# Image keys computed with the image prompt as the stationary operand, then transposed back, and one V projection moved ahead of the first scores

## The chip, the cores and the metric

The kernel runs on one core of one Trainium2 chip. The metric is the device time of one execution in microseconds, taken as the median over repeated executions. A profile of one execution is taken by the hardware profiler. In it TensorE is called PE (matmuls) and PEld (the loads of its stationary operand), VectorE is DVE, ScalarE is ACT, GpSimd is POOL and SyncE, which issues all transfers of this kernel, is SP.

## The reference, cut to what matters

A cross attention with 20 heads of 16 columns for 8 batches of 256 queries. Each batch has 112 text tokens and 8 image tokens; text and image tokens have key and value weights of their own, and two separate softmaxes are added.

```python
text = encoder_hidden_states[:, :end_pos]        # (8, 112, 512)
ip_h = encoder_hidden_states[:, end_pos:]        # (8, 8, 512)
q = _split_heads(hidden_states @ w_q, HEADS)     # (8, 256, 320) @ (320, 320)
k = _split_heads(text @ w_k, HEADS)              # w_k is (512, 320)
v = _split_heads(text @ w_v, HEADS)
out_text = _merge_heads(_sdpa(q, k, v))
k_ip = _split_heads(ip_h @ w_k_ip, HEADS)        # 64 token rows in all
v_ip = _split_heads(ip_h @ w_v_ip, HEADS)
out_ip = _merge_heads(_sdpa(q, k_ip, v_ip, mask=mask_ip))
out = (out_text + out_ip) @ w_out + b_out + residual
```

## The kernel before, in words

Everything is float32 kept exact by splitting: an operand is written as a high part (rounded to the matmul's float32r, by ACT: `split`, `high_...`) and a low part (the rest, by DVE or POOL: `low_...`), and a product is three matmuls, high x high, high x low and low x high (`three`, line 416). A semaphore counts each of these steps. Each engine runs its own hand-written list in order, so an instruction that waits holds up everything behind it on its engine.

The part ahead of the loop over batches (`every_step`) is what the change touches. On PE it is, in order: `project_k(0)`, the text keys of batches 0 to 3, 36 matmuls over the four 128-row chunks of the context; `image_keys()`, the keys of the 64 image tokens of all batches; `project_q(0)`, the queries of batch 0, 24 matmuls; `project_k(1)`, the text keys of batches 4 to 7; `image_values()`; `project_v(0)`, the values of batch 0, 12 matmuls (called V0 below); two score tiles `score_a(0, 0, n)` of batch 0; `project_q(1)`; then the other eight score tiles with V1 to V4 between them, the transposition of the maxima, and V5 to V7. A score tile is two matmuls, and DVE reads it with a maximum and an addition (`read_a`). There are two score banks, so tile n waits until tile n - 2 has been read (`a_free`, `a_used`). V5 to V7 end the part, and step 0 of the loop waits until ACT has copied V7.

In `image_keys` of before the weight `wkip` (128 x 128 blocks) is stationary and the 64 columns of the image prompt `cip` move, so 3 column blocks x 4 chunks x 3 products are 36 matmuls, and keys come out as needed: column on the partition, token along the row, 64 columns of each block in one PSUM bank, `ip_key_bank`.

What waits for the image keys. ACT copies their high part (`high_image_keys`, three copies) and DVE takes the low part (`low_image_keys`); both are in order with other work. On DVE the split of the second half of the context (`split(K_SPLIT - 1)`, rows `ctx_hl<-raw,ctx_hl` of 128 x 1792) stands right behind `low_image_keys`, and `project_k(1)` on PE waits for that split. On SP `store_keys(0)` waits for both parts of the image keys and of batches 0 to 3 (`kh_done` 4, `kl_done` 4), writes them to DRAM (`k_dram`), and the loads of keys and queries of batch 0 (`keys`, `queries`) follow; the first score tile waits for these.

```python
            low_image_keys()                 # DVE, behind low_keys of half 0
            split(K_SPLIT - 1)               # its result lets project_k(1) start
```

The constants `con` (128 rows) hold a few grid columns, an identity matrix and the columns for sums. Two transfers bring them: columns 0 to `SMALL` early (`grid_in`), the rest after the weights (`con_in`).

Of the kernel before, what the change touches and what calls it, by code (L numbers as in the profile page):

```python
# [27 lines left out]
P = 128  # L28
B, S, D, C = 8, 256, 320, 512
H, DH = 20, 16  # L30
TEXT, IP = 112, 8
# [5 lines left out]
CC = C // P  # L37
XC = 3
DP = XC * P
# [11 lines left out]
SECOND = YG + QT  # L51
LOWER = SECOND + 1
SHIFT_ROWS = LOWER + 1
SMALL = SHIFT_ROWS + 2
IDENT = SMALL
SUM_COLS = IDENT + P
BLOCK = SUM_COLS + 3 * 32
CONSTS = BLOCK + DP

# [30 lines left out]
def build(nc, xT, x, ctxT, ctx_ipT, bbox, wq, wk, wv, wk_ip, wv_ip, w_out, b_out, consts, out):  # L90
    ctx = ExitStack()
    with ctx:
        def sb(name, shape, dt=F32):
            return ctx.enter_context(nc.sbuf_tensor(name, shape, dt))

        def sem(name):
            return ctx.enter_context(nc.semaphore(name))
# [66 lines left out]
        pip = sb("pip", [P, XC, S], F32R)  # L164
        vipn = sb("vipn", [B * IP, DP])
        vm = sb("vm", [P, DP])
        vr = [sb(f"vr{k}", [P, DP]) for k in range(2)]
        vip_h, vip_l = (sb(n, [P, DP], F32R) for n in ("vip_h", "vip_l"))
        on_h, on_l = (ctx_hl[:, 1, n * XC * S:(n + 1) * XC * S].rearrange("p (c n) -> p c n", c=XC) for n in range(2))
# [4 lines left out]
        a_bank = bank[0:2]  # L174
        max_bank = a_bank[0]
        ip_key_bank = bank[5]
        b_bank = bank[2:4]
        oz_bank = bank[4:6]
        spare = bank[6:8]
# [12 lines left out]
        ctx_in = sem("ctx_in")  # L192
        zeroed, ones_set, mask_ready, mask_step = (sem(n) for n in ("zeroed", "ones_set", "mask_ready", "mask_step"))
        k_ready, kh_done, kl_done, k_stored = (sem(n) for n in ("k_ready", "kh_done", "kl_done", "k_stored"))
        vipn_ready, vipn_done, vipn_stored = (sem(n) for n in ("vipn_ready", "vipn_done", "vipn_stored"))

        xh_done, xl_done = sem("xh_done"), sem("xl_done")
# [218 lines left out]
        def _(pe):  # L416
            def three(out_ap, products, start=True, stop=True):

                for n, (lhsT, rhs) in enumerate(products):
                    mm = pe.matmul(out_ap, lhsT, rhs, start=start and n == 0, stop=stop and n == len(products) - 1)  # L420
                return mm

            def image_keys():
                pe.wait_ge(high, KIP_SPLIT)
                pe.wait_ge(low, KIP_SPLIT)
                for m in range(XC):
                    mm = three(ip_key_bank[:, 64 * m:64 * m + 64],
                               [(w[:, j, m * P:(m + 1) * P], t[:, j, 0:B * IP]) for j in range(CC)
                                for w, t in ((wkip_h, cip_h), (wkip_h, cip_l), (wkip_l, cip_h))])
                mm.then_inc(k_ready, 1)  # L430


            def project_k(half):

# [35 lines left out]
            def project_v(b):  # L470

                if b >= 4:
                    pe.wait_ge(va_done, b - 3)
                n = slice(b * TEXT, (b + 1) * TEXT)
                three(v_bank[b % 4][0:TEXT, 0:D],
                      [(t[:, j, n], w[:, j, :]) for j in range(CC)
                       for t, w in ((ctx_h, wv_h), (ctx_h, wv_l), (ctx_l, wv_h))]).then_inc(va_ready, 1)
# [20 lines left out]
            def score_a(c, k, n):  # L498
                a_free(c, n)
                mul_a(k, n)  # L500
# [215 lines left out]
            pe.wait_ge(high, Q_SPLIT)  # L716
            pe.wait_ge(low, Q_SPLIT)
            project_q(0)
            pe.wait_ge(high, K_SPLIT)
            pe.wait_ge(low, K_SPLIT)  # L720
            pe.wait_ge(kl_done, 4)
# [4 lines left out]
            pe.wait_ge(wv_low, 1)  # L726
            pe.wait_ge(kl_done, 7)
            project_v(0)
            score_a(0, 0, 0)
            score_a(0, 0, 1)  # L730
            pe.wait_ge(vipn_done, 1)
            project_q(1)
            for n in range(2, 2 * GROUPS):
                score_a(0, 0, n)
                if n % 2 and n < 9:
                    project_v((n - 1) // 2)
            project_v(4)
            pe.wait_ge(ql_done, 4)
            transpose_max(0)
# [11 lines left out]
        def _(act):  # L751
# [188 lines left out]

            for m in range(XC):
                high_keys(m, 0)
            split(K_SPLIT - 1)
            high_image_keys()
            late_split(0)
# [404 lines left out]
```

## Time and profile before

| | |
|---|---|
| median of 3 runs | 203.29 us (202.69 to 207.42) |
| profiled execution, its own time | 203.91 us |
| its span, first to last instruction | 202.1 us |
| PE busy | 180.4 us (89%), 1608 matmuls |
| DVE busy | 148.8 us (74%) |
| ACT busy | 129.5 us (64%) |
| POOL busy | 104.7 us (52%) |
| chain that ended last, by engine | PE 50%, DVE 15%, ACT 10%, SP's queue 9%, DMA 8%, issue 5% |

The timeline lists instructions by start time, with neighbours of one kind merged: start, length, engine, line, operation, result<-operands, stationary x partitions for matmuls, count, and in brackets how long the engine had stood idle and what ended it. A matmul's length includes the way through the array, so back to back matmuls start closer together than they are long. The chain that ended last is followed back from the last instruction; "issue" in it is time in which nothing that the profile shows was waited for.

### The profile page before, as it was taken

The numbers are of one execution on the slowest core, as the hardware profiler recorded it, in microseconds if no ns is written. First come the engines' busy times: TensorE is split into PE (matmuls) and PEld (weight loads), VectorE is DVE, ScalarE is ACT, GpSimd is POOL, SyncE is SP. The second block draws the span as 40 slices with busy tenths as digits, with TensorE's granted clock in tenths as the row PEclk, the third lists the DMA queues.
The fourth block names the chain that finished last, engine by engine and source line by source line (L and its number), as shares of the span: only waits on it lengthen the run. The fifth ranks groups of instructions, "written<-read, shape, count | busy, mean of one in ns | idle before, by whom it ended". The sixth has DMA issues, their size and how long they took to land.

```text
span 202.1 us, 4663 instructions
## 1 busy us (share of the span) xinstructions
PE 180.4 (89%) x1608; PEld 146.2 (72%) x1608; DVE 148.8 (74%) x355; ACT 129.5 (64%) x298; POOL 104.7 (52%) x107
## 2 busy tenths in 40 slices
PE   0899998999799899999999999999999978998973
PEld 0799897999786486869686767767695846766642
DVE  1758908476757879887969777798779799778672
ACT  4576825133369669847873885699377749849750
POOL 7013195305345578738665764687385556638030
PEclk9999999999999999999999999999999999999999
DMA  6999967899963854767747797628656772220211
GB/s 159 380 398 395 374 213 173 214 312 259 229 202 105 175 138 133 226 145 202 253 113 168 210 286 172 203 88 256 153 163 188 208 158 74 65 76 0 68 65 65
DMA packets 35814, 37.72 MB, mean 187 GB/s; under 512 B 11216, under 2 KB 34000, under 8 KB 35792
## 3 DMA queue, kind: packets, MB, share of 16 engines
q1 hardware_dynamic: 35792, 37.44, 64.3%
q8 instruction: 13, 0.21, 0.5%
q14 instruction: 9, 0.07, 0.1%
HBM read 25.63 MB, written 11.47 MB: 184 GB/s over the span
## 4 chain that ended last, share of the span: by engine, by line
PE 50%; DVE 15%; ACT 10%; SPq 9%; DMA 8%; issue 5%; POOL 1%; DVEq 0%; POOLq 0%; ACTq 0%
PE bank L420 28%; PE bank L492 6%; PE bank L570 6%; PE bank L584 5%; SPq L298 5%; DVE negmax L1048 5%; ACT raw L827 4%; PE bank L525 3%; DMA k_dram<-late 2%; DMA x_raw<-xT 2%; DMA qs<-q_dram 2%; DVE late L1122 2%; SPq L316 2%; ACT log_z L869 2%; DVE late L1088 2%
## 5 line engine op out<-in xcount | busy, mean ns | idle before, releaser
L1048 DVE TENSOR_REDUCE negmax<-bank 128x4 f32<-128x448 f32 x80 | 49.9, 624 | 19.9 <-PE bank L492 19.3
L827 ACT ACTIVATE raw<-bank 112x512 f32<-112x512 f32 x80 | 46.4, 599 | 2.9 <-PE bank L525 1.5
L1210 POOL TENSOR_TENSOR x_l<-x_raw,x_h 128x768 fp32r<-128x768 f32 x8 | 15.4, 1920 | 17.0 <-ACT x_h L764 17.0
L1261 POOL TENSOR_TENSOR late<-late 128x256 f32<-128x256 f32 x20 | 14.7, 734 | 17.0 <-DVE late L1097 17.0
L420 PE MATMUL bank<-ctx_hl,key_w 128*128 128x448 f32 x72 | 17.9, 414 | 5.9 <-DVE ctx_hl L974 5.7
L570 PE MATMUL bank<-raw,v 112*32 112x256 f32 x320 | 22.0, 385 | 1.2 <-DVE late L1097 0.4
L584 PE MATMUL bank<-raw,con 112*32 112x256 f32 x320 | 22.1, 382 | 0.0
L1210 POOL TENSOR_TENSOR ctx_hl<-late,ctx_hl 128x256 fp32r<-128x256 f32 x20 | 14.7, 736 | 13.8 <-ACT ctx_hl L854 10.3
L420 PEld LDWEIGHTS bank<-ctx_hl,key_w 128*128 128x128 f32 x72 | 15.7, 221 | 7.5 <-ACT ctx_hl L759 5.7
L420 PE MATMUL bank<-wo_h,ctx_hl 128*128 128x320 f32 x80 | 19.9, 318 | 1.0 <-DVE ctx_hl L974 1.0
L492 PE MATMUL bank<-key_w 96*128 96x240 f32 x80 | 17.0, 304 | 3.8 <-DVE ips L1051 1.4
L869 ACT ACTIVATE log_z<-bank 128x256 f32<-128x256 f32 x24 | 9.2, 385 | 16.9 <-PE bank L584 16.7
L492 PE MATMUL bank<-ks,qs 96*128 96x240 f32 x80 | 16.1, 299 | 3.5 <-DVE ips L1051 1.4
L420 PE MATMUL bank<-x_l,wq_h 128*128 128x256 f32 x72 | 18.9, 278 | 0.0
L492 PEld LDWEIGHTS bank<-key_w 96*128 96x128 f32 x80 | 11.7, 188 | 9.7 <-DVE ips L1051 5.3
L492 PEld LDWEIGHTS bank<-ks,qs 96*128 96x128 f32 x80 | 11.6, 188 | 8.0 <-DVE ips L1051 4.1
L525 PE MATMUL bank<-qs,ks 100*112 100x256 f32 x80 | 15.9, 284 | 1.6 <-DMA qs<-shift 1.1
L525 PE MATMUL bank<-key_w 100*112 100x256 f32 x80 | 15.5, 286 | 0.0
L570 PEld LDWEIGHTS bank<-raw,v 112*32 112x32 f32 x320 | 8.2, 109 | 10.0 <-issue 5.5
L1252 POOL TENSOR_TENSOR xb<-late,bias 128x640 f32<-128x640 f32 x8 | 12.6, 1575 | 5.4 <-DVE late L1122 5.4
L420 PEld LDWEIGHTS bank<-wo_h,ctx_hl 128*128 128x128 f32 x80 | 13.7, 188 | 2.2 <-issue 2.1
L420 PE MATMUL bank<-wv_h,ctx_hl 128*112 128x320 f32 x64 | 15.1, 310 | 0.0
(103 smaller groups left out, 460.1 us busy)
## 6 DMA issues: line engine op xcount, KB each, us to landing
x_raw<-xT SPq DMA_DIRECT2D x8, 384.0 KB, 4.3
q_dram<-q_h SPq DMA_DIRECT2D x8, 384.0 KB, 3.8
q_dram<-q_l SPq DMA_DIRECT2D x8, 384.0 KB, 3.8
late<-x SPq DMA_DIRECT2D x8, 320.0 KB, 3.2
out<-late SPq DMA_DIRECT2D x8, 320.0 KB, 2.5
qs<-q_dram SPq DMA_DIRECT2D x12, 192.0 KB, 3.5
k_dram<-late SPq DMA_DIRECT2D x4, 480.0 KB, 4.3
key_w<-q_dram SPq DMA_DIRECT2D x9, 192.0 KB, 3.3
```

Source lines behind the costliest of these rows:

```text
L298: sp.dma_start(ks[k][r:r + DH, pairs, ab, :].bitcast(F32), k_dram[blk % 2, pairs, ab, :, c, :].rearrange("p d n -> d p n")).then_inc(ks_in ...
L420: mm = pe.matmul(out_ap, lhsT, rhs, start=start and n == 0, stop=stop and n == len(products) - 1)
L492: mm = pe.matmul(a_bank[n % 2][:, 2 * KEYS * p:2 * KEYS * (p + 1)], qs[k][0:STACK, 2 * g + p, t * P:(t + 1) * P], ks[k][0:STACK, 2 * g + p ...
L525: mm = pe.matmul(banks[p % len(banks)][0:TEXT, S * ab:S * ab + S], ks[k][0:STACK + SHIFT, p, ab, 0:TEXT], qs[k][0:STACK + SHIFT, p, :], st ...
L570: mm = pe.matmul(oz_bank[(k + c) % 2][32 * j:32 * j + 32, 0:S], v[k][:, 2 * p + ab, :], probs[:, p, S * ab:S * ab + S], start=n < 4, stop= ...
L584: mm = pe.matmul(sums(b, k, c)[32 * j:32 * j + 32, :], con[0:TEXT, SUM_COLS + 32 * cols:SUM_COLS + 32 * cols + 32], probs[:, p, S * ab:S * ...
L827: nc.scalar.activation(probs[:, p, :], b_banks(b)[p % len(b_banks(b))][0:TEXT, :], ACT.Exp, scale=SCALE).then_inc(p_done, 1)
L869: nc.scalar.activation(log_z[:, turn, :], sums(b, k, c), ACT.Ln).then_inc(log_done, 1)
L1048: nc.vector.tensor_reduce(negmax[:, t, :, 2 * g:2 * g + 2].rearrange("p a q -> p q a"), s[:, :, 0:TEXT].rearrange("p (q a) n -> p q a n", ...
L1210: sub = lambda o, a, b: nc.gpsimd.tensor_tensor(o, a, b, ALU.subtract)
L1252: nc.gpsimd.tensor_tensor(xb[:], x_res[:], bias[:].unsqueeze(1).to_broadcast([P, QT, D]), ALU.add).then_inc(xb_done, 1)
L1261: nc.gpsimd.tensor_tensor(on[:, c, :], ot[:, c, :], oi[:, c, :], ALU.add).then_inc(on_done, 1)
```

## The change

`image_keys` now takes the image prompt as the stationary operand (64 columns) and lets the 384 columns of the key weights move: 4 chunks x 3 products, 12 matmuls, with the 64 token rows on the partitions, in bank 3. ACT copies these rows as they are to SBUF (`ip_rows`, in a buffer that is used later for the image values), and three transpositions on PE, behind `project_q(0)`, put them back into the form of before in `ip_key_bank`. They multiply by the identity, which is why `IDENT` moves to the early part of `con` (135 columns instead of 7). In the score part, V1 stands ahead of the first two score tiles; V2 and V3 follow tiles 3 and 5, and V4 still follows tile 9.

```diff
-SMALL = SHIFT_ROWS + 2
-IDENT = SMALL
-SUM_COLS = IDENT + P
+IDENT = SHIFT_ROWS + 2
+SMALL = IDENT + P
+SUM_COLS = SMALL
...
+        ip_rows = vm[0:B * IP]
+        ip_rows_bank = bank[3]
...
             def image_keys():
                 pe.wait_ge(high, KIP_SPLIT)
                 pe.wait_ge(low, KIP_SPLIT)
+                three(ip_rows_bank[0:B * IP, 0:DP],
+                      [(t[:, j, 0:B * IP], w[:, j, :]) for j in range(CC)
+                       for t, w in ((cip_h, wkip_h), (cip_l, wkip_h), (cip_h, wkip_l))]).then_inc(ip_rows_ready, 1)
+
+            def transpose_image_keys():
+                pe.wait_ge(ip_rows_done, 1)
+                pe.wait_ge(grid_in, 16)
                 for m in range(XC):
-                    mm = three(ip_key_bank[:, 64 * m:64 * m + 64],
-                               [(w[:, j, m * P:(m + 1) * P], t[:, j, 0:B * IP]) for j in range(CC)
-                                for w, t in ((wkip_h, cip_h), (wkip_h, cip_l), (wkip_l, cip_h))])
+                    mm = pe.transpose(ip_key_bank[:, 64 * m:64 * m + 64], ip_rows[:, m * P:(m + 1) * P],
+                                      ident[0:B * IP, 0:B * IP])
                 mm.then_inc(k_ready, 1)
...
             project_q(0)
+            transpose_image_keys()
...
             project_v(0)
+            project_v(1)
             score_a(0, 0, 0)
             score_a(0, 0, 1)
...
-                if n % 2 and n < 9:
-                    project_v((n - 1) // 2)
+                if n in (3, 5):
+                    project_v((n + 1) // 2)
...
             for m in range(XC):
                 high_keys(m, 0)
+            act.wait_ge(ip_rows_ready, 1)
+            copy(ip_rows, ip_rows_bank[0:B * IP, 0:DP]).then_inc(ip_rows_done, 1)
             split(K_SPLIT - 1)
             high_image_keys()
```

Two places show how instructions move. A row is a line of code, an operation, result<-operands, the result's size, what it waits for, and a count.

On PE, between the queries of batch 0 (`x_l,wq_l` ends them) and the text keys of batches 4 to 7 (`ctx_hl,key_w`), there stands before:

```order
L420 MATMUL bank<-x_l,wq_h 128x256
L420 MATMUL bank<-x_l,wq_l 128x256
L420 MATMUL bank<-ctx_hl,key_w 128x448 [waits kl_done,low,high]
L420 MATMUL bank<-ctx_hl,key_w 128x448 x35
L420 MATMUL bank<-key_w,cip_h 128x384 [waits vip_low,late_high,ql_done]
```

and now:

```order
L423 MATMUL bank<-x_l,wq_h 128x256
L423 MATMUL bank<-x_l,wq_l 128x256
L437 MATMUL bank<-con,vm 128x64 [waits grid_in,ip_rows_done]
L437 MATMUL bank<-con,vm 128x64 x2
L423 MATMUL bank<-ctx_hl,key_w 128x448 [waits kl_done,low,high]
L423 MATMUL bank<-ctx_hl,key_w 128x448 x35
L423 MATMUL bank<-key_w,cip_h 128x384 [waits vip_low,late_high,ql_done]
```

The image keys are now finished behind the queries; they were finished ahead of them before. On ACT the copy of the rows (`vm<-bank`) is put in ahead of the split of the context's second half (`ctx_hl<-raw`), with the keys' high part (`late<-bank 128x8x8`) behind both. The rows of now:

```order
L780 CAST late<-bank 128x4x112 [waits k_ready] x3
L954 COPY vm<-bank 64x384 [waits ip_rows_ready]
L769 CAST ctx_hl<-raw 128x4x448 [waits ctx_in]
L786 CAST late<-bank 128x8x8 [waits k_ready]
L786 CAST late<-bank 128x8x8 x2
L793 CAST wv_h<-wv_raw 128x1280 [waits wv_in]
L806 CAST q_h<-bank 128x512 [waits q_ready]
```

The second place is on PE around score tiles 6 to 9 of batch 0 (`ks,qs`; two matmuls to a tile). Before, V3 (`wv_h,ctx_hl`; only its last matmul is shown) stands between tiles 7 and 8:

```order
L492 MATMUL bank<-ks,qs 128x240 [waits a_used,ks_in1,qs_in1]
L492 MATMUL bank<-ks,qs 128x240
L492 MATMUL bank<-ks,qs 128x240 [waits a_used]
L492 MATMUL bank<-ks,qs 128x240
...
L420 MATMUL bank<-wv_h,ctx_hl 112x320
L492 MATMUL bank<-ks,qs 128x240 [waits a_used]
L492 MATMUL bank<-ks,qs 128x240
L492 MATMUL bank<-ks,qs 128x240 [waits a_used]
L492 MATMUL bank<-ks,qs 128x240
L420 MATMUL bank<-wv_h,ctx_hl 112x320 [waits va_done]
```

and now nothing stands between them:

```order
L423 MATMUL bank<-wv_h,ctx_hl 112x320
L500 MATMUL bank<-ks,qs 128x240 [waits a_used,ks_in1,qs_in1]
L500 MATMUL bank<-ks,qs 128x240
L500 MATMUL bank<-ks,qs 128x240 [waits a_used]
L500 MATMUL bank<-ks,qs 128x240
L500 MATMUL bank<-ks,qs 128x240 [waits a_used]
L500 MATMUL bank<-ks,qs 128x240
L500 MATMUL bank<-ks,qs 128x240 [waits a_used]
L500 MATMUL bank<-ks,qs 128x240
L423 MATMUL bank<-wv_h,ctx_hl 112x320 [waits va_done]
```

Tiles 6, 7, 8 and 9 now follow one another on PE, each held by DVE's reading of the tile two before it. The orders of DVE, POOL and SP are the same as before.

## Rows read from the trace of the kernel before

**Rows 1.** Timeline of PE from the first matmul to the first scores.

```profile
5.71 10.36 PE L420 MATMUL bank<-ctx_hl,key_w 128*128 128x448 f32 x36 [5.71 <-DVE ctx_hl L974]
15.91 0.19 PE L420 MATMUL bank<-cip_h,key_w 128*128 128x64 f32 x1
...
19.73 0.28 PE L420 MATMUL bank<-cip_h,key_w 128*128 128x64 f32 x1
19.85 0.36 PE L420 MATMUL bank<-x_h,wq_h 128*128 128x256 f32 x1
...
22.56 0.28 PE L420 MATMUL bank<-x_l,wq_l 128*128 128x256 f32 x1
23.04 7.53 PE L420 MATMUL bank<-ctx_hl,key_w 128*128 128x448 f32 x36 [0.20 <-issue]
30.41 0.51 PE L420 MATMUL bank<-key_w,cip_h 128*128 128x384 f32 x2
...
32.52 0.31 PE L420 MATMUL bank<-wv_h,ctx_hl 128*112 128x320 f32 x1
...
35.54 0.71 PE L492 MATMUL bank<-ks,qs 96*128 96x240 f32 x4 [1.10 <-DMA qs<-q_dram]
```

**Rows 2.** Timeline of ACT, the same stretch.

```profile
13.14 0.62 ACT L763 CAST x_h<-x_raw 128x512 fp32r<-128x512 f32 x1
...
16.54 1.69 ACT L759 CAST ctx_hl<-raw 128x1792 fp32r<-128x1792 f32 x1
20.05 0.44 ACT L776 CAST late<-bank 128x64 fp32r<-128x64 f32 x3 [1.82 <-PE bank L420]
...
32.72 0.47 ACT L954 COPY vipn<-bank 64x384 f32<-64x384 f32 x1 [0.68 <-PE bank L420]
```

**Rows 3.** Timeline of DVE, the same stretch.

```profile
15.25 2.69 DVE L974 TENSOR_TENSOR wq_l<-wq_raw,wq_h 128x1152 fp32r<-128x1152 f32 x1 [0.22 <-ACT wq_h L759]
...
20.53 0.49 DVE L974 TENSOR_TENSOR late<-bank,late 128x64 fp32r<-128x64 f32 x3 [0.99 <-ACT late L776]
20.93 2.02 DVE L974 TENSOR_TENSOR ctx_hl<-raw,ctx_hl 128x1792 fp32r<-128x1792 f32 x1
```

**Rows 4.** Timeline of SP's queue: the first write of the keys to DRAM.

```profile
21.09 0.90 SPq L378 DMA_DIRECT2D k_dram<-late  x2
```

**Rows 5.** The chain that ended last, its piece ahead of the first scores.

```profile
31.57 3.92 DMA qs<-q_dram
```

**Rows 6.** Timeline of PE in the score part of batch 0, to step 0.

```profile
43.34 0.61 PE L492 MATMUL bank<-ks,qs 96*128 96x240 f32 x4
43.78 0.31 PE L420 MATMUL bank<-wv_h,ctx_hl 128*112 128x320 f32 x1
...
46.00 0.31 PE L420 MATMUL bank<-wv_h,ctx_hl 128*112 128x320 f32 x1
...
47.76 0.38 PE L506 MATMUL bank<-con,negmax 128*20 128x128 f32 x2
...
54.49 0.69 PE L492 MATMUL bank<-key_w 96*128 96x240 f32 x4 [1.06 <-ACT raw L939]
```

**Rows 7.** Timeline of DVE reading score tiles 0, 1 and 6.

```profile
36.14 0.63 DVE L1048 TENSOR_REDUCE negmax<-bank 128x4 f32<-128x448 f32 x1 [1.25 <-PE bank L492]
36.68 0.18 DVE L1051 TENSOR_TENSOR ips<-bank,mask 128x32 f32<-128x32 f32 x1
36.78 0.62 DVE L1048 TENSOR_REDUCE negmax<-bank 128x4 f32<-128x448 f32 x1
...
43.77 0.62 DVE L1048 TENSOR_REDUCE negmax<-bank 128x4 f32<-128x448 f32 x1 [0.86 <-PE bank L492]
```

**Rows 8.** Transfers issued at 5.92 us: KB and time from issue to landing.

```profile
x_raw<-xT SPq DMA_DIRECT2D x1, 384.0 KB, 6.3
```

**Rows 9.** PE from 5.7 to 8 us by form: busy, mean ns of one, idle before.

```profile
L420 PE MATMUL bank<-ctx_hl,key_w 128*128 128x448 f32 x6 | 2.6, 598 | 5.7 <-DVE ctx_hl L974 5.7
```

**Rows 10.** Engines from 6 to 8 us; behind POOL: granted clock, DMA share, GB/s.

```profile
6.00:8.00 2.00, 2.00 (x6) 1.79 (x6) 1.02 (x2) 1.46 (x4) 0.00 (x0) 1.00 1.10 373
```

More of the change, by code:

```diff
@@ L194, in build @@
         k_ready, kh_done, kl_done, k_stored = (sem(n) for n in ("k_ready", "kh_done", "kl_done", "k_stored"))
+        ip_rows_ready, ip_rows_done = sem("ip_rows_ready"), sem("ip_rows_done")
         vipn_ready, vipn_done, vipn_stored = (sem(n) for n in ("vipn_ready", "vipn_done", "vipn_stored"))
```

## The prediction, made blind

> **What bounds the kernel now.** I read the page first: PE is busy for 89% of the span and holds half of the chain that ended last, so a microsecond that PE loses ahead of the loop is lost for good, unless it falls into a wait. Then I read the timelines of the four engines and of SP's queue side by side for 15 to 55 us, where the change lies, and the piece of the chain there. The reader is to see two things. First, PE has next to no slack: from 5.71 us on it waits 0.2 us ahead of `project_k(1)` and 1.1 us ahead of the first scores, for the queries' load [rows 1]. Second, the image keys stand at the head of two queues. The last of their 36 matmuls starts at 19.73 and ends at 20.01; ACT, which had been idle, takes them at 20.05; DVE follows at 20.53, and only then splits the context, from 20.93 to 22.95; `project_k(1)` starts on PE at 23.04 [rows 1 to 3]. SP writes the keys at 21.09, as soon as DVE has the low part, and the chain runs on from there to the queries' load, which lands at 31.57 + 3.92 = 35.49, and to the scores at 35.54 [rows 1, 4, 5]. So `project_k(1)` is tied today to the time of the image keys and not to PE: the queries' last matmul had ended at 22.84.
>
> **The change, part by part.**
>
> *Image rows.* The 36 matmuls take from 15.91 to 19.85, 3.94 us [rows 1]. The twelve new ones have the shape of the image values (384 moving columns), which hold PE from 30.41 to 32.52, 2.11 us, and reach ACT at 32.72, 2.31 us after their start [rows 1, 2]. Their stationary operand is half as wide, but I take no gain for that: the moving side is the same, and both shapes stay back to back. So the rows are at ACT at 15.91 + 2.31 = 18.22, and `project_q(0)` starts at 18.02 instead of 19.85, 1.83 us earlier. Its own inputs allow this only just: DVE ends `wq_l` at 15.25 + 2.69 = 17.94 [rows 3]. The queries take 22.68 - 19.85 = 2.83 us of PE (24 at the same spacing), so they are through at 20.85.
>
> *Copy of the rows on ACT.* The price is 0.47 us [rows 2], from 18.22 to 18.7. ACT did the context's split from 16.54 to 18.23 and then stood idle for 1.82 us [rows 2]; now it waits first, copies, and splits until about 20.3. DVE needs that split at 22.3 (below), so the copy and the wait cost nothing. If this cover were gone they would cost up to 2.1 us.
>
> *Transpositions.* Three of 128 x 64. The nearest row has two for 0.38 us from the start of the first to the end of the second [rows 6]; with a third I take 0.5 us, and bounds of 0.3 and 0.9 (twice, and a wider load each). They start at 20.85, since the rows have been in SBUF from 18.7 on, and the image keys are complete at 21.35. This is **1.34 us later** than 20.01, although PE has less to do: what is late is late because the transpositions stand behind the 2.83 us of queries.
>
> *What waits behind them.* On ACT the high part, then `wv_h` and the queries' high part, which delays nothing that is waited for. On DVE the low part moves from 20.53 to 21.87, the context's split from 20.93 to 22.27, ending at 24.29, and `project_k(1)` starts at 23.04 + 1.34 = 24.38. PE gives back what it won and more: it has nothing to do from 21.35 to 24.38. This is the step of the forecast that counts. On SP the write of the keys moves from 21.09 to 22.43. Everything on SP down to the queries' load is issued one behind the other, so it lands at 35.49 + 1.34 = 36.83 at the latest. It could be earlier, since the early loads still fill the transfer queue at 21 us, but PE won't see it, as follows.
>
> *V1 ahead of the scores.* From the start of `project_k(1)` to the start of V0 there are 32.52 - 23.04 = 9.48 us. A pair of tiles takes 43.78 - 43.34 = 0.44 us, and V3 and a pair together 46.00 - 43.78 = 2.22 us, so a V projection takes 1.78 us [rows 1, 6]. PE reaches the first tile at 24.38 + 9.48 + 2 x 1.78 = 37.42, after the load's 36.83: the wait of 1.10 us is gone. The tiles start 1.88 us later than 35.54, with one V projection of 1.78 us less to come: **+0.10 us** net. So removing the wait just pays for the late start.
>
> *Tiles 6 to 9 without V3 between them.* Up to tile 5 V2 and V3 take the places of V1 and V2, and PE is the slower partner. Then DVE sets the pace: it starts to read 0.43 us after PE starts a pair (43.77 - 43.34), a tile takes it 0.54 + 0.18 = 0.72 us, and the next starts 0.64 us after it [rows 6, 7]. Counting from the start of tile 6 as 0: DVE has read tile 6 at 1.15 and tile 7 at 1.79. Tile 8 starts at about 1.2 and tile 9 at about 1.85, and with 0.22 us for the last, V4 starts at 2.07 to 2.1. Before, the same stretch was two pairs at 0.44 = 0.88 us besides V3. PE idles **1.2 us** here (2.08 - 0.88), in two pieces of 0.75 and 0.4 us. V4 to V7, the transposed maxima and step 0 at 54.49 follow back to back or behind ACT's copy of V7 [rows 6], so nothing takes it in. Bounds: 0.9 if the two engines overlap by one more semaphore, 1.4 if DVE's read of the queries' low part falls in between.
>
> *The constants.* The early transfer grows from 3.5 to 67.5 KB, ahead of the first queries' input. At 373 GB/s [rows 10] that is 0.17 us. That input lands at 5.92 + 6.3 = 12.22 and ACT takes it at 13.14 without having waited [rows 2, 8], so the cost is nothing, and 0.2 us at most.
>
> **Sum:** 0.10 + 1.2 = **+1.3 us**. From the profiled execution's 203.91 (span 202.1 and 1.8 around it) this makes 205.2; the median of the runs shown is 0.6 lower than that execution, so 203.29 + 1.3 = **204.6 us**. The bounds of the terms give +0.7 to +2.1, or 204.0 to 205.4.
>
> **The rivals.**
>
> *A. The late start is partly absorbed: no change.* The loads of batch 1 and the image softmax of batch 0 have slack that shifts may fall into, and DVE's pace may cost less if tile 9 is not what V4 waits for. PE's 1.06 us ahead of step 0 at 54.49 speaks against it: this wait is for the copy of V7, which moves along with PE [rows 6]. It would give -0.3 to +0.7: 203.0 to 204.0. Chance 0.20.
>
> *B. PE's clock falls in the new gap: slower.* PE now idles for about 3 us between the queries and `project_k(1)`. The trace shows no gap over 1.1 us once PE runs, but it shows what stands behind the first gap of 5.71 us: the first six matmuls of 448 columns last 598 ns each, though the granted clock reads 1.00, the upper level of 2.4 GHz [rows 9, 10], and 36 of them take 10.36 us instead of 7.53 [rows 1], part of it waiting for splits. If `project_k(1)` started that way it would cost 1.5 to 2.8 us more, all of it on PE: +2.8 to +4.1, 206.1 to 207.4. That the new gap is only half as long as the one in the trace speaks against it. Chance 0.13. The Trainium skill (TensorE: Matmul & The Clock Gate, Why this matters for your kernels) warns of idle gaps between bursts of matmuls, after which the clock returns to half rate. No row shows such a fall in mid-kernel here, so the trace neither bears the rule out nor refutes it; going by that page, the time would be this rival's.
>
> *C. The intended gain comes: faster.* This needs `project_k(1)` to start no later than today. The mechanism is the order on DVE: it decides if the image keys reach PSUM by 20.05, that is if the transpositions ran ahead of 20 us, but they stand behind queries that can't begin before 17.94 [rows 3]. Then PE would start the tiles at 23.04 + 9.48 + 3.56 = 36.08, net 0.54 - 1.78 = -1.24 us. With DVE's 1.2 us behind it nothing is left; with that hidden too, 202.1 comes out. Chance 0.07. Even this is within 2%.
>
> *D. A load of batch 1 becomes late.* SP's work moves by 1.3 to 1.9 us while PE moves by 1.3, so a load that arrived just in time would add up to 0.6 us, and more if transfers collide: +1.9 to +2.8, 205.2 to 206.1. Chance 0.12.
>
> **How the numbers follow.** The forecast has a chance of 0.48 (204.0 to 205.4), A 0.20, B 0.13, D 0.12, C 0.07. The range that holds the time 8 times in 10 leaves out half of C and of B and the far ends of the others by the scatter of a median (the three runs lie 0.6 us and more apart): 202.6 to 206.6. A change of over 2% is 4.1 us, about what a measurement of this kernel can tell from no change. Faster by that is out of reach of every case (the most is -1.24 us): 0.01. Slower by that takes the upper end of B or two cases together: 0.05. Within 2%: 0.94.
>
> **What would show each step.** In the profile of the changed kernel: the rows' twelve matmuls from about 15.9 to 18.0 and the queries starting there; the copy `vm<-bank` on ACT at 18.2; the transpositions at 20.85 and the high part on ACT at 21.4; `project_k(1)` at 24.4 behind an idle time of about 3 us that DVE's `ctx_hl` ended; the first tiles at 37.4 with no wait for a load; two short waits for DVE's `ips` around tiles 8 and 9, 1.2 us in all; step 0 at 55.8 instead of 54.49. The forecast is wrong if `project_k(1)` starts near 23 us (C), if its 36 matmuls take much over 7.5 us (B), or if the distance that is there at step 0 shrinks or grows behind it (A, D).

## The result and the profile after

| | before | after |
|---|---|---|
| median, us | 203.31 (202.69 to 207.42, 4 runs) | 208.52 (206.04 to 214.05, 4 runs) |
| profiled execution: time, span, mean granted clock | 203.91, 202.1, 1.000 | 206.9, 205.0, 0.992 |

The ratio is 1.0143, with a 95% interval of 1.0084 to 1.0202: the change makes the kernel about 2.9 us slower, from 203.3 to 206.2. Two of the four executions of after had a lower mean granted clock (0.975 and 0.950, without a profile to show where it fell); they are in the median and not in the ratio. The 206.2 lies in the range that was given, 202.6 to 206.6, near its upper end, and outside the forecast's own 204.0 to 205.4; the median lies outside both.

The page of after has fewer PE instructions than before (1587 against 1608) and the same busy time, 180.1 against 180.4 us. PE was not given more to do; the rest is idle time and clock.

```profile
span 205.0 us, 4623 instructions
PE 180.1 (88%) x1587; PEld 145.1 (71%) x1587; DVE 148.6 (72%) x355; ACT 129.2 (63%) x299; POOL 105.4 (51%) x107
PEclk9999969999999999999999999999999999999999
```

The row PEclk has one low slice, the sixth of 40, at 25.6 to 30.8 us. PE's timeline of after, to be laid beside [rows 1, 6]:

```profile
15.82 0.33 PE L423 MATMUL bank<-key_w,cip_h 128*64 128x384 f32 x1
...
18.66 0.36 PE L423 MATMUL bank<-x_h,wq_h 128*128 128x256 f32 x1 [0.59 <-issue]
...
21.55 0.39 PE L437 MATMUL bank<-con,vm 64*128 64x64 f32 x3
24.98 9.09 PE L423 MATMUL bank<-ctx_hl,key_w 128*128 128x448 f32 x36 [3.03 <-DVE ctx_hl L986]
...
39.50 0.61 PE L500 MATMUL bank<-ks,qs 96*128 96x240 f32 x4
...
48.41 1.11 PE L500 MATMUL bank<-ks,qs 96*128 96x240 f32 x4 [0.60 <-DVE ips L1063]
...
58.14 0.69 PE L500 MATMUL bank<-key_w 96*128 96x240 f32 x4 [1.35 <-ACT raw L949]
```

The chain from the image rows to `project_k(1)` reads on ACT and DVE as it was forecast, 0.6 us later from the queries on ([rows 2, 3] for before):

```profile
18.10 0.47 ACT L954 COPY vm<-bank 64x384 f32<-64x384 f32 x1 [1.00 <-PE bank L423]
21.98 0.45 ACT L786 CAST late<-bank 128x64 fp32r<-128x64 f32 x3 [1.81 <-PE bank L437]
```

```profile
15.84 2.71 DVE L986 TENSOR_TENSOR wq_l<-wq_raw,wq_h 128x1152 fp32r<-128x1152 f32 x1 [0.21 <-ACT wq_h L769]
22.46 0.49 DVE L986 TENSOR_TENSOR late<-bank,late 128x64 fp32r<-128x64 f32 x3 [2.31 <-ACT late L786]
22.86 2.02 DVE L986 TENSOR_TENSOR ctx_hl<-raw,ctx_hl 128x1792 fp32r<-128x1792 f32 x1
```

`project_k(1)` starts 1.94 us later than before (24.98 against 23.04) and takes 9.09 us instead of 7.53. The windows of after show why it is longer (behind POOL: granted clock, DMA share, GB/s):

```profile
24.00:25.00 1.00, 0.02 (x1) 0.05 (x1) 1.00 (x2) 1.00 (x3) 0.00 (x0) 1.00 1.03 392
25.00:26.00 1.00, 1.00 (x4) 0.92 (x5) 1.00 (x3) 1.00 (x2) 0.21 (x1) 0.71 1.05 405
26.00:27.00 1.00, 1.00 (x5) 0.87 (x4) 1.00 (x1) 0.64 (x2) 1.00 (x1) 0.50 1.03 315
...
28.00:29.00 1.00, 1.00 (x4) 0.87 (x4) 0.00 (x0) 0.00 (x0) 1.00 (x1) 0.58 1.07 362
29.00:30.00 1.00, 1.00 (x7) 0.93 (x6) 0.00 (x0) 0.00 (x0) 1.00 (x1) 1.00 0.94 326
```

Right behind the new gap of 3.03 us the granted clock falls to 0.50 (1.2 GHz), PE does 4 or 5 matmuls in a microsecond instead of 7, and the clock is back before 30 us. This is rival B in the profiled execution. But one of the four executions kept a mean clock of 1.000 and still had a span of 204.3, 2.2 more than the profiled one of before. So the clock can't be all of it, and the experiments have to split the loss in three: the late image keys, the clock, and V1's new place.

Step 0 starts 3.65 us later than before and the span is 2.9 longer, so some 0.7 us is regained behind step 0. The two traces show where the distance changes. A wait of 0.5 us for DVE's `ips` comes once in each step. It stands at 96.54 in before and at 100.00 in after, 3.46 us apart, and two steps later at 134.22 and 136.70, only 2.48 apart: these two steps took 37.68 us in before and 36.70 in after. Near 166 us, where PE waits for a load of shifts, after waits longer again (first before, then after), and the distance is 3.05:

```profile
165.84 0.72 PE L525 MATMUL bank<-qs,ks 100*112 100x256 f32 x4 [1.10 <-DMA qs<-shift]
```

```profile
168.89 0.73 PE L533 MATMUL bank<-qs,ks 100*112 100x256 f32 x4 [1.52 <-DMA qs<-shift]
```

Why the steps of before took longer, no run tested. Their length differs between the profiled executions (18.3 to 19.1 us), and with it the span.

### The profile page after: what moved, and what is told of

It is laid out like the page before. It is cut to its first block, busy times and chain, and to the rows that moved or that the text cites. A ratio compares the mean times of both kernels' runs of the same rounds, so it can differ in the third digit from the quotient of the medians.

```text
span 205.0 us, 4623 instructions
## 1 busy us (share of the span) xinstructions
PE 180.1 (88%) x1587; PEld 145.1 (71%) x1587; DVE 148.6 (72%) x355; ACT 129.2 (63%) x299; POOL 105.4 (51%) x107
## 4 chain that ended last, share of the span: by engine, by line
PE 57%; DVE 14%; ACT 8%; SPq 7%; DMA 7%; issue 5%; POOL 1%; DVEq 0%; POOLq 0%; ACTq 0%
PE bank L423 34%; PE bank L578 6%; PE bank L500 6%; PE bank L592 6%; DVE negmax L1060 6%; PE bank L533 4%; ACT raw L837 4%; SPq L301 3%; DMA q_dram<-q_l 2%; SPq L319 2%; DMA x_raw<-xT 2%; DVE ctx_hl L986 1%; DVE pip L986 1%; DMA raw<-ctxT 1%; DMA qs<-shift 1%
## 5 line engine op out<-in xcount | busy, mean ns | idle before, releaser
L423 PE MATMUL bank<-ctx_hl,key_w 128*128 128x448 f32 x72 | 19.4, 441 | 8.7 <-DVE ctx_hl L986 8.7
L423 PEld LDWEIGHTS bank<-ctx_hl,key_w 128*128 128x128 f32 x72 | 17.0, 239 | 10.5 <-ACT ctx_hl L769 5.6
```

## The experiments

A single execution of one kernel differs from the next by 1 to 2 us, more where the clock falls, so I also compare spans of executions whose mean clock is about 1 (0.9965 and over). The kernel before has 20 such executions beside the experiments, with a mean span of 201.57 us (199.8 to 203.1). They come from three rounds: 201.93 us (3 executions; beside e1, e2, e3 and e7), 202.02 (5; e4, e5, e8, e9) and 201.29 (12; e10 to e13). A difference of 0.5 us against the mean of all 20 is therefore no finding. Times within a kernel are from its one profiled execution.

**Which part costs.** First the three parts alone. e1 has the new image keys and constants with V0 to V4 where they stood before:

```diff
             project_v(0)
-            project_v(1)
...
-                if n in (3, 5):
-                    project_v((n + 1) // 2)
+                if n % 2 and n < 9:
+                    project_v((n - 1) // 2)
```

> The new image keys with the V projections in their old places. Theory (late keys on DVE, and the clock): project_k(1) starts 1.3 to 1.9 us later than the 23.04 of the kernel before, behind about 3 us of idle PE that DVE's ctx_hl ends; the first tiles still wait for the queries' load and start 1.3 to 1.9 us later than 35.54; no short waits of DVE around tiles 8 and 9. Where the granted clock stays at 1.00 the span is 202.1 + 1.3 to 1.9; where it falls in project_k(1) that takes up to 1.6 us more there, but part of it hides in the wait for the load. Rival (the delay of the changed kernel comes from the order of the V projections): span within 0.5 us of 202.1.

Measured: ratio 1.014 (1.0031 to 1.0249). The gap of 3.03 us and the fall of the clock are there as in after, and the spans too: 204.9 and 204.8 us at clock 0.983.

```profile
25.04 9.08 PE L423 MATMUL bank<-ctx_hl,key_w 128*128 128x448 f32 x36 [3.03 <-DVE ctx_hl L985]
...
56.58 0.69 PE L500 MATMUL bank<-key_w 96*128 96x240 f32 x4 [1.06 <-ACT raw L948]
```

So the new image keys without V1's move already lose as much as the whole change. At step 0, V1's place adds 58.14 - 56.58 = 1.56 us, and 1.81 us of distance are still there at 153 us (the wait for `ips` at 153.34 in e1, 155.15 in after). At the end of the two profiled executions it is gone, but this pair can't price V1's place: e1 waits longer for the shifts near 168 us and its clock falls there a second time, which after's does not.

```profile
168.12 0.72 PE L533 MATMUL bank<-qs,ks 100*112 100x256 f32 x4 [2.56 <-DMA qs<-shift]
```

The granted clock of e1 is 0.50 from 170 to 172 us.

e2 has only V1's move, on the kernel before:

```diff
             project_v(0)
+            project_v(1)
...
-                if n % 2 and n < 9:
-                    project_v((n - 1) // 2)
+                if n in (3, 5):
+                    project_v((n + 1) // 2)
```

> Only V1 moved ahead of the first tiles; image keys as before. Theory: the tiles start at 34.3 + 1.78 = 36.1 without a wait, net -1.2 us, and DVE's pace at tiles 8 and 9 gives 1.2 us back, so the span is within 0.4 us of 202.1. Rival (the pace is hidden behind something else): 201.0. Rival (V1's place alone makes the kernel slower): 203 or more.

Measured: 0.9964 (0.9882 to 1.0046), no difference that can be seen; only two of its ten executions have a clock of about 1, with spans of 201.2 and 199.9. The first tiles start without a wait and tile 8 waits 0.59 us for DVE, as forecast, and no net loss comes of it. The profiled execution shows something else: the clock falls with PE busy throughout, behind the 64-column matmuls of the image keys of before. The same matmuls stand in before, e3, e8, e10 and e11, whose clock does not fall there.

```profile
18.00:20.00 2.00, 2.00 (x20) 2.00 (x19) 2.00 (x4) 0.93 (x1) 0.00 (x0) 1.00 1.02 400
20.00:22.00 2.00, 2.00 (x14) 2.00 (x14) 1.65 (x5) 1.60 (x4) 0.00 (x0) 0.72 1.00 359
22.00:24.00 2.00, 2.00 (x12) 2.00 (x10) 1.34 (x2) 0.59 (x1) 0.00 (x0) 0.50 1.04 394
```

e3 has only the layout of the constants:

```diff
-SMALL = SHIFT_ROWS + 2
-IDENT = SMALL
-SUM_COLS = IDENT + P
+IDENT = SHIFT_ROWS + 2
+SMALL = IDENT + P
+SUM_COLS = SMALL
```

> Only the layout of the constants: the early transfer grows from 3.5 to 67.5 KB. In the changed kernel ACT took the image key weights at 12.36 instead of 11.76 and the low part of wq was ready at 18.55 instead of 17.94, 0.6 us later. If the larger transfer does that, these two times show here and the span grows by 0.2 to 0.6 us; if it was the scatter of the early loads between executions, the span stays within 0.3 us of 202.1.

Measured: 0.9995 (0.9947 to 1.0043). The two times did show: ACT took the weights at 12.54 and the low part of `wq` was ready at 18.70. But e2, which has the old constants, is as late (12.61 and 18.77), so it is the scatter of the early loads, and before's profile is an early one. The constants cost nothing that can be seen.

**Late keys or the clock?** e7 is the changed kernel with eleven matmuls behind the transpositions that only keep PE busy in the gap; their result is overwritten, and nothing uses it.

```diff
             project_q(0)
             transpose_image_keys()
+            for _ in range(11):
+                pe.matmul(bank[1][:, 0:448], wk_h[:, 0, 0:P], ctx_h[:, 0, half_keys[0]], start=True, stop=True)
```

> The changed kernel with 11 more matmuls of 448 columns behind the transpositions, into a bank that project_k(1) overwrites: they fill about 2.3 of PE's 3 us of idle time and should delay nothing. Clock theory: granted clock 1.00 throughout in every run, project_k(1) takes 7.5 us instead of 9.1, span 203.3 to 204.3, and the runs scatter less than those of the changed kernel. Rival (project_k(1) was slow because its operands were read while DMA and POOL were busy): project_k(1) stays at about 9 us, span about 205.

Measured: 1.0112 (1.0025 to 1.0198). PE's timeline of e7:

```profile
22.09 2.50 PE L729 MATMUL bank<-ctx_hl,key_w 128*128 128x448 f32 x11
25.19 7.53 PE L423 MATMUL bank<-ctx_hl,key_w 128*128 128x448 f32 x36 [0.60 <-issue]
...
57.19 0.68 PE L500 MATMUL bank<-key_w 96*128 96x240 f32 x4 [1.72 <-issue]
```

The gap is 0.60 us, the clock stays up in all four executions (0.997 to 1.000), and `project_k(1)` takes 7.53 us again. Their spans are 205.0, 205.0, 204.0 and 204.0, a mean of 204.50: 2.9 us over the mean of before at the same clock (2.6 over its own round), and more than the 203.3 to 204.3 expected. So most of the loss stands with the clock at its upper level. What the fall costs shows at step 0, 58.14 - 57.19 = 0.95 us (and 56.58 - 56.07 = 0.51 between e1 and e13 below); at the end it is 0 to 1 us (after has 205.0 with the fall and 204.3 without it).

e13 is e1 with the same eleven matmuls, that is the late image keys alone at full clock.

> The new image keys with the V projections in their old places, and the same 11 filling matmuls behind the transpositions. It prices the late image keys by themselves, at the upper clock. Theory: project_k(1) starts at about 25.1 and takes 7.5 us, the first tiles still wait for the queries' load until about 37.4 (1.9 us later than before), the low part of batch 1's queries is stored about 43.4, and step 0 starts at about 56.3; with V1 ahead of the tiles (the run with the filled gap before) it started at 57.19, so V1's place costs 0.9 us there and the span is 203.2 to 204.2. Rival (V1's place costs nothing): step 0 at 57.2 and the span of that run, 204.0 to 205.0.

Measured: 1.0108 (1.0009 to 1.0206), spans 203.1, 205.0, 206.0 and 203.3, mean 204.35. `project_k(1)` starts at 24.88 (+1.84) and step 0 at 56.07, +1.58 on before and 1.12 ahead of e7. At the end the means are 204.35 and 204.50, though the two profiled executions lie 1.9 us apart (203.1 and 205.0). With four executions each, V1's place can't be told from nothing at the end, and the late keys hold most of the loss.

**Image keys in time.** e4 puts the transpositions behind the first eight matmuls of `project_q(0)`, and on ACT the context's split ahead of the copy of the rows:

```diff
-            project_q(0)
-            transpose_image_keys()
+            project_q(0, transpose_image_keys)
...
-            act.wait_ge(ip_rows_ready, 1)
-            copy(ip_rows, ip_rows_bank[0:B * IP, 0:DP]).then_inc(ip_rows_done, 1)
             split(K_SPLIT - 1)
+            act.wait_ge(ip_rows_ready, 1)
+            copy(ip_rows, ip_rows_bank[0:B * IP, 0:DP]).then_inc(ip_rows_done, 1)
```

> The changed kernel with the three transpositions moved from behind project_q(0) to behind its first third, and ACT's split of the context ahead of its copy of the rows. Theory (the place of the transpositions on PE makes the image keys late): the high part on ACT starts at about 20.1 as in the kernel before instead of 21.98, project_k(1) at about 23.1 instead of 24.98, PE's gap ahead of it is about 1.2 us instead of 3.0 and the clock stays at 1.00 in project_k(1); V1 still delays the first tiles to 36.2 and the low part of batch 1's queries to 42.2, so step 0 starts at about 55.1 and the span is about 202.7. Rival (something else in the new image keys costs the time, the copy on ACT or the bank): project_k(1) stays at 24 or later, span 204 to 205.

Measured: 1.0026 (0.9987 to 1.0064), the same as before. PE and ACT:

```profile
19.83 0.39 PE L437 MATMUL bank<-con,vm 64*128 64x64 f32 x3
...
23.26 7.53 PE L423 MATMUL bank<-ctx_hl,key_w 128*128 128x448 f32 x36 [0.95 <-issue]
...
55.02 0.69 PE L502 MATMUL bank<-key_w 96*128 96x240 f32 x4 [1.50 <-issue]
```

```profile
20.26 0.45 ACT L787 CAST late<-bank 128x64 fp32r<-128x64 f32 x3 [1.12 <-PE bank L437]
```

ACT has the image keys at 20.26 (before 20.05, after 21.98) and `project_k(1)` starts 0.22 us later than before. Its five executions at a clock of about 1 have a mean span of 202.02: 2.5 us under e7's, 0.45 over the mean of all of before's and level with those of its own round. The place of the transpositions behind the queries is the cause of nearly all of the loss, and it isn't the new form of the keys as such. (ACT's order was changed along with it and not tested alone. In after ACT ends the context's split at 20.18, and DVE takes it up only at 22.86, so that order wasn't what was waited for.) But even in time the new keys bring nothing: PE has less to do and waits for DVE instead.

**What bounds step 0.** The forecast put 1.2 us of the loss on DVE's pace at tiles 6 to 9. e5 gives PE work there, on the changed kernel: V4 between tiles 7 and 8, V5 behind tile 9.

```diff
-                if n in (3, 5):
+                if n in (3, 5, 7):
                     project_v((n + 1) // 2)
-            project_v(4)
+            project_v(5)
...
-            for b in range(5, B):
+            for b in range(6, B):
```

> The changed kernel with V4 between tiles 7 and 8 and V5 behind tile 9, so that DVE's reading has a V projection to hide behind. Theory of the forecast (DVE's pace at tiles 8 and 9 costs 1.2 us at the end): PE's two waits go and step 0 starts 1.2 us earlier than in the changed kernel, span lower by 1.2 at a like clock. Theory after the result (step 0 waits for the load of batch 1's queries, which starts from the low part of those queries on DVE and has moved with the first tiles): the waits go, but PE then waits longer ahead of step 0, which still starts 12.6 to 13.0 us behind the store of the low part, and the span changes by less than 0.4 us.

Measured: 1.0262 (1.0178 to 1.0346) against before, where after had 1.0143: not faster than after, and with a second fall of the clock. PE's timeline of e5:

```profile
49.15 0.61 PE L500 MATMUL bank<-ks,qs 96*128 96x240 f32 x4
...
57.94 0.69 PE L500 MATMUL bank<-key_w 96*128 96x240 f32 x4 [2.69 <-issue]
```

The waits for DVE are gone: PE ends V7 at 55.25 instead of 56.79, 0.27 of it because e5 was that much ahead at the first tile, so the waits had cost PE 1.27 us. All of it reappears as a longer wait ahead of step 0, which starts within 0.2 us of after's, 2.2 us behind the end of ACT's copy of V7 at 55.71. So something else bounds step 0. What moves along with it in all kernels are batch 1's loads on SP (queries, then value rows and shifts), which SP issues behind the store of `q_l(1)` and the two stores of keys. SP's queue in before and in after:

```profile
41.65 0.38 SPq L308 DMA_DIRECT2D q_dram<-q_l  x1
42.12 1.31 SPq L378 DMA_DIRECT2D k_dram<-late  x2
43.47 3.39 SPq L382 DMA_DIRECT2D k_dram<-late  x2
46.96 1.58 SPq L316 DMA_DIRECT2D key_w<-q_dram  x3
```

```profile
45.51 0.38 SPq L311 DMA_DIRECT2D q_dram<-q_l  x1
45.99 1.11 SPq L381 DMA_DIRECT2D k_dram<-late  x2
47.14 2.98 SPq L385 DMA_DIRECT2D k_dram<-late  x2
50.22 1.58 SPq L319 DMA_DIRECT2D key_w<-q_dram  x3
```

The queries' loads start at 46.96 before and step 0 at 54.49; 50.22 and 58.14 after; 50.12 and 57.94 in e5; 46.98 and 55.02 in e4. The distance is 7.5 to 8.0 us in these and up to 8.8 in the others, so the issue alone doesn't fix step 0. The landing does. Batch 1's queries come in three loads of 320 KB, and the third lands last. In us:

| | third load issued | took | landed | V7 copied | step 0 starts |
|---|---|---|---|---|---|
| before | 48.1 | 6.2 | 54.3 | 53.90 | 54.49 |
| after | 51.3 | 6.6 | 57.9 | 57.24 | 58.14 |
| e7 | 50.0 | 7.0 | 57.0 | 55.93 | 57.19 |
| e13 | 49.3 | 6.5 | 55.8 | 55.22 | 56.07 |
| e4 | 48.1 | 6.7 | 54.8 | 53.98 | 55.02 |
| e5 | 51.2 | 6.5 | 57.7 | 55.71 | 57.94 |
| e3 | 48.0 | 7.5 | 55.5 | 53.72 | 55.64 |
| e10 | 47.6 | 6.1 | 53.7 | 53.58 | 53.84 |

In all fourteen profiled executions step 0 starts 0.1 to 0.3 us behind this landing, while it starts 0.3 to 2.2 us behind the copy of V7. So the profile's "ACT raw" in before and after names the wrong one of two waits: PE waits for the queries, in before as well. It isn't the value rows: the first of them lands at 54.9 in before, after step 0 has started.

The gap of 2.69 us also brought a second fall of the clock in e5: the granted clock is 0.81 from 58 to 60 us and 0.50 from 60 to 62.

e8 tests this from the other side, on the kernel before: `project_q(1)` ahead of all tiles, on DVE its low part ahead of the tiles' reading, so that its store can go earlier, and a V behind each pair of tiles.

```diff
-            score_a(0, 0, 0)
-            score_a(0, 0, 1)
             pe.wait_ge(vipn_done, 1)
             project_q(1)
-            for n in range(2, 2 * GROUPS):
+            for n in range(2 * GROUPS):
                 score_a(0, 0, n)
-                if n % 2 and n < 9:
-                    project_v((n - 1) // 2)
-            project_v(4)
+                if n in (1, 3, 5, 7):
+                    project_v((n + 1) // 2)
+            project_v(5)
...
-            for n in range(4):
-                read_a(0, n)
             low_q(1, 0)
             low_q(1, 1)
-            for n in range(4, 2 * GROUPS):
+            for n in range(2 * GROUPS):
                 read_a(0, n)
```

> The kernel before with project_q(1) ahead of the first tiles instead of behind them (DVE takes the low part first), and one V projection behind each pair of tiles. Theory (step 0 hangs on the store of batch 1's queries): the tiles start 1.6 us later than 35.54, but the low part of the queries is stored about 0.8 us earlier than 41.65 (SP's queue of key loads ends at 40.3 and bounds it), step 0 starts at about 53.7 instead of 54.49 and the span is 201.3. Rival (what counts is when the first tiles start or how much PE has behind them): step 0 and span later by up to 1.6 us or unchanged.

Measured: 0.9999 (0.9952 to 1.0046). The store goes at 40.56 (before 41.65), but the queries' loads only at 46.42 (46.96). SP waits with them until the queries have reached DRAM (`q_stored`), and the stores of keys stand between; in e11 below, which has none between, they still go at 46.23. Step 0 at 54.22 waits 1.82 us; 53.7 was expected. PE has V7 behind it 1.03 us earlier than in before and starts step 0 only 0.27 earlier. e9, which is e8's order with e4's image keys, does the same: step 0 at 54.20 behind 2.26 us of waiting, and then a fall of the clock.

> The changed image keys with early transpositions and project_q(1) ahead of the first tiles. Theory: project_k(1) starts at about 23.1, step 0 at about 53.7, span about 201.3, like the same move without the new image keys: these then bring nothing, since DVE and SP set the start. Rival (the new image keys save PE 1.5 us that shows once the tiles are out of the way): 0.5 to 1.5 us below that.

Its four executions spread over 202.96 to 211.45 us, with one at a clock of about 1 (span 201.2), so no ratio can be given.

e10 is the direct test, on the kernel before: SP issues batch 1's loads ahead of the stores of the second half of the keys.

```diff
-            store_keys(1)
             sp.wait_ge(qs_in[0], 16 * 3)
             queries(1, 1, 0)
             sp.wait_ge(vipn_stored, 16)
             load_vr(0, 0)
             load_vr(1, 1)
             shifts(0, 0)
+            store_keys(1)
```

> The kernel before with one change on SP: the loads of batch 1's queries, of the image values and the shifts of batch 0 go ahead of the writes of the second half of the keys instead of behind them. Theory (step 0 waits for the load of batch 1's queries, which stands behind those writes in SP's list and in the transfer queue): the load is issued when the queries have reached DRAM, at about 46, lands before 52, and step 0 starts right behind the copy of V7, at 53.9 instead of 54.49; span about 201.5. Rival (the writes of the keys are then what comes too late): a new wait in step 0 or 1, span 202.1 or more.

Measured: 0.9954 (0.9912 to 0.9996), about 0.9 us faster than before. It is the only one of the versions whose interval lies below 1, and only just; at a clock of about 1 it is 0.4 us under before's mean in its round (200.90 against 201.29, four executions against twelve). So the gain is small and hardly clear of the noise. SP and PE of e10:

```profile
46.69 1.33 SPq L316 DMA_DIRECT2D key_w<-q_dram  x3
```

```profile
53.84 0.69 PE L492 MATMUL bank<-key_w 96*128 96x240 f32 x4 [0.72 <-ACT raw L939]
```

The wait is down from 1.06 to 0.72 us, and step 0 is 0.65 us earlier than before; the other 0.3 us PE had ahead of the wait. The loads go only 0.27 us earlier, but are issued faster, and the last lands at 53.7 instead of 54.3, now within 0.2 us of the end of ACT's copy. So the load of the queries did bound step 0 of before, by some 0.3 us. The edit moved the value rows and shifts along; that the queries count is read from the landings, and not tested alone.

e11 is e10's order of SP with e8's of PE; e12 is that with e4's image keys.

> Both: the kernel before with project_q(1) ahead of the first tiles and SP's loads of batch 1's queries ahead of the writes of the keys. Theory: the 1.82 us that PE waited ahead of step 0 in the run with project_q(1) first shrink to the copy of V7, about 0.8 us; step 0 starts at about 53.1 and the span is about 200.4. Rival (the writes come too late): no gain over 201.5.

> The same with the new image keys and early transpositions. Theory (project_k(1) starts at 23.0 to 23.3 with either form of the image keys, set by DVE): step 0 and span as without them, within 0.4 us of 200.4. Rival (fewer matmuls on PE pay off here): 1 us or more below.

Measured: 0.9986 (0.9947 to 1.0026) and 0.9967 (0.9932 to 1.0003). Step 0 comes at 53.56 (expected 53.1) and 52.84 us, the earliest of all, and yet neither can be told from e10 (mean spans at a clock of about 1: 200.73 and 200.55, against e10's 200.90). Part of where it goes can be read. e12 is 1.0 us ahead of e10 at step 0 and still 1.1 ahead at 150 us; then it waits longer for the shifts, which leaves 0.6, and behind that wait its clock falls. First e12, then e10:

```profile
163.56 0.77 PE L535 MATMUL bank<-qs,ks 100*112 100x256 f32 x4 [1.43 <-DMA qs<-shift]
```

```profile
164.18 0.73 PE L525 MATMUL bank<-qs,ks 100*112 100x256 f32 x4 [0.92 <-DMA qs<-shift]
```

No run tested this wait.

## Why the prediction was right, and where it was not

**The direction and the main step: right.** Slower, by less than 2%, was the forecast, and 1.4% was measured. That the 206.2 us fall into the wide range is owed to the rivals that widened it: the forecast's own bounds ended at 205.4. "What is late is late because the transpositions stand behind the 2.83 us of queries" was the step of the forecast that counts, and e4 shows it: with the transpositions moved ahead, the loss goes from 2.9 to at most 0.45 us. The image rows took 15.82 to about 17.9 (forecast 2.11 us), the copy 0.47, the three transpositions 0.39 (forecast 0.5), and the gap on PE was 3.03 us (forecast 24.38 - 21.35 = 3.03; that it agrees to the hundredth is luck, since both of its ends came 0.6 us late). The constants cost nothing (e3).

**The size: too small.** Forecast +1.3 us, measured +2.9 (+1.7 to +4.1). In the order of the steps:

- *"Its own inputs allow this only just."* `project_q(0)` was put at 18.02, since DVE ends `wq_l` at 17.94. In after DVE ended it at 18.55 and the queries started at 18.66. The new order takes away 1.8 us of slack that those inputs had, so that the scatter of the early loads now reaches the path. Every other profile is later than before's here as well, and with the image keys of before it costs little: ACT takes the image keys' weight at 12.36 in after, 11.76 in before, 12.39 in e10 and 12.54 in e3, and the last two still start `project_k(1)` at 23.02 and 23.17. Missing term: **+0.6 us**. `project_k(1)` was 1.94 late, not 1.34. The slack should have been named as cover that the step uses up, with a bound in the range.
- *The clock (rival B, chance 0.13).* It fell in the profiled execution behind a gap of exactly the forecast length, and 36 matmuls took 1.56 us more (the rival said 1.5 to 2.8). The objection, that this gap was half as long as the first, was worth nothing: the trace of before had no gap between 1.1 and 5.7 us, so it said nothing on 3 us. The fall isn't the main cause, though: e7 without it is as slow. It explains 0 to 1 us.
- *V1, "+0.10 us net", and DVE's pace, "+1.2 us ... nothing takes it in".* On PE both came as forecast. From the start of tile 6 to V4 there are 49.36 - 47.20 = 2.16 us against the 0.88 of before, and e5 shows that the waits cost PE 1.27 us. PE ends V7 3.36 us later than before, which is about 0.10 + 1.2 + 0.6 (the slack) + 1.56 (the clock). What failed is "nothing takes it in": step 0 doesn't wait for PE and the copy of V7 alone. The step that had it wrong is that PE's wait ahead of step 0 "is for the copy of V7, which moves along with PE". The row named ACT, but the queries' load landed behind that copy, at 54.3 in before and at 57.9 in after. It hangs on another chain: with V1 ahead of the tiles, `project_q(1)` and with it the store of `q_l(1)` go later, and so do batch 1's loads. The store moved by 3.86 us, with e1 by 2.11 (43.76), so 1.75 of it is V1's place. This was rival D's mechanism, with a chance of 0.12 and up to 0.6 us: step 0 starts 0.90 us behind the copy of V7 in after, 0.59 in before, 1.26 in e7 and 2.2 in e5. Since the two chains end so close together, shortening the one (e5) gains nothing.
- *V1's place as a whole.* At step 0 it costs 1.1 to 1.6 us (e13 against e7, of which 0.3 is an earlier `project_k(1)`; e1 against after); at the end it isn't resolved (204.35 against 204.50; e2 alone isn't slower).

So the sum left out the slack and the clock, and it read the wait at step 0 for the wrong chain. How much each is worth at the end is known only roughly. e13, the late keys alone at full clock, has a ratio that makes +2.2 us (0.2 to 4.2), and a mean span 2.8 us over before's, but its profiled execution lies only 1.0 us over before's. At step 0 it is 1.58 later. The rest of the difference stays open; steps of 18.3 to 19.1 us in the one or the other execution are of its size.

## What to carry to other kernels

A cheaper form of an operation is worth what its consumer starts earlier. Here PE saved 1.8 us and lost it again, since the added last step stood behind work whose inputs came later; put a new dependent step where its input is ready, and count the slack that a moved block had on its own inputs as cover. A wait that the trace gives to an engine's copy may be for a transfer that lands behind it: look up when each thing that the code waits for was there, and compare over several versions which of them the start follows. Gaps on PE from about 1.4 us on are to be avoided or filled, for their own length and for the clock that may fall behind them.

## What the runs showed of the hardware

Seven gaps on PE of over 2 us once it runs are in the profiled executions: 2.26, 2.37, 2.56, 2.69, 3.03, 3.03 and 3.04 us (e9, e3, e1 near 168 us, e5, after, e1, and e5 ahead of `project_k(1)`). Each was followed by a stretch with a granted clock of 0.50 (1.2 GHz; in after from about 25.4 to 28.8 us). Of shorter gaps some were and some weren't: 1.43 (e12), 1.54 (e2), 1.76 (e3) and 1.89 us (e9), all in the wait for the shifts near 165 us, were followed by a fall, and 1.41 (e7), 1.47 (e13), 1.49 and 1.50 (e4), 1.52 (after), 1.72 (e7) and 1.82 us (e8) were not. e3's windows show a fall at step 0:

```profile
54.00:56.00 2.00, 0.36 (x2) 0.40 (x3) 0.00 (x0) 0.55 (x4) 0.00 (x0) 0.87 1.16 213
56.00:58.00 2.00, 2.00 (x11) 2.00 (x11) 1.45 (x4) 0.00 (x0) 1.67 (x2) 0.50 0.92 195
```

The Trainium skill (TensorE: Matmul & The Clock Gate, Why this matters for your kernels) warns of idle gaps between bursts; the runs bear that out for gaps of 2.3 us and more, and in part for gaps of 1.4 to 1.9. With the gap of 3 us filled (e7, e13) the mean clock was 0.997 or more in all eight executions. It is not a certainty: one execution of after had a mean clock of 1.000, without a profile to show its gap. And a gap isn't needed, as e2's fall at 20.9 us with PE busy shows; what brought that one stays open.

A load of 320 KB took 6.0 to 7.5 us from issue to landing at the same place in the program (the third load of batch 1's queries, fourteen profiled executions). In e3, which is before but for the layout of the constants, it took 7.5 against 6.2; PE waited 2.37 us ahead of step 0 instead of 1.06, and the clock fell behind that wait.
